# The second attention's first scores and differences in front of the first attention's

### What is the reference?

```python
x = x + _L0_xattn_ref(_layernorm(x), ctx_1024, ...)   # the first attention
x = x + _L0_ffn_ref(_layernorm(x), ...)               # the second attention, then the experts

# in _L0_xattn_ref
sim = jnp.einsum('bhid,bjd->bhij', q, k)
attn = jax.nn.softmax(sim, axis=-1)
out = jnp.einsum('bhij,bjd->bhid', attn, v)
...
ff = xn @ Wff1
h, gate = (ff[..., :FF_INNER], ff[..., FF_INNER:])
out = out + jax.nn.silu(gate) * h @ Wff2

# in _L0_ffn_ref
scores = jnp.einsum('bhqd,bhkd->bhqk', q, k) / jnp.sqrt(jnp.float32(D))
attn = jax.nn.softmax(scores, axis=-1)
o = jnp.einsum('bhqk,bhkd->bhqd', attn, v)
```

### What does the change do?

In the steps that run both attentions, the first tile's scores of the second attention are put in front of those of the first attention on TensorE, and its maximum and differences in front of those of the first on VectorE. On ScalarE the two exponentials of the first tile change places, one in front of the loop and one behind the first `tanh`; in the first step, which has the first attention alone, the exponential stands behind the first `tanh` too.

```diff
@@ ScalarE
                     queries1_in(s, range(K2_AT, HP))
-                    exp1(s, 0)
+                    if s.attn2:
+                        exp2(s, 0)
                 else:
                     values2_in(s)
                 for p in range(TILES):
                     if s.attn1:
                         tanh(s, p)
                         if p == 0:
+                            exp1(s, 0)
                             if s.attn2:
-                                exp2(s, 0)
                                 values2_in(s)
                             keys1_in(s, "V", v1)
@@ VectorE
                 if s.attn2:
                     queries2_in(s)
                 if s.attn1:
-                    scores1_in(s, 0)
                     if s.attn2:
                         scores2_in(s, 0)
+                    scores1_in(s, 0)
                     gate_times(s, 0)
                     sums1(s, 0)
@@ TensorE
+                if s.attn2:
+                    scores2(s, 0)
                 if s.attn1:
                     wait_read(pe, s, "K")
                     scores1(s, 0)
-                if s.attn2:
-                    scores2(s, 0)
                 if not s.attn1:
                     scores2(s, 1)
```

### Where does the old version spend its time?

How to read it: one execution, slowest core, us unless ns; L and a number is a source line. 1 busy time by engine, 2 the same in 40 slices (tenths; PEclk the granted TensorE clock), 3 DMA queues, 4 the chain that set the end, 5 groups by cost and what they waited for, 6 DMA issues and landing times.

```text
span 637.9 us, 18566 instructions
## 1 busy us (share of the span) xinstructions
PE 554.1 (87%) x7401; PEld 430.6 (68%) x7401; DVE 446.7 (70%) x1136; ACT 377.3 (59%) x624; POOL 311.2 (49%) x312
## 2 busy tenths in 40 slices
PE   2788899999999999999999999999999573399994
PEld 1556666777677668676776777676767352399994
DVE  5565398579767976896589469936974664477773
ACT  4465467557646764677467556755772240388881
POOL 6333544256525644563545454535551711277774
PEclk9989999999999999999999999999999786599998
DMA  9570000000000000000000000030000590233330
GB/s 222 133 244 2 2 2 2 2 2 11 26 2 2 20 18 2 2 20 18 2 11 19 9 2 12 19 130 29 12 19 9 154 212 1 83 90 103 91 107 16
DMA packets 25546, 29.64 MB, mean 46 GB/s; under 512 B 5744, under 2 KB 21109, under 8 KB 25473
## 3 DMA queue, kind: packets, MB, share of 16 engines
q1 hardware_dynamic: 22688, 22.26, 13.0%
q0 software_dynamic: 2784, 6.32, 2.9%
HBM read 16.86 MB, written 12.16 MB: 45 GB/s over the span
## 4 chain that ended last, share of the span: by engine, by line
PE 48%; DVE 36%; issue 5%; ACT 4%; POOL 4%; DMA 1%; POOLq 0%; SPq 0%; DVEq 0%; ACTq 0%
PE score L1154 23%; PE shared L1154 20%; DVE max L896 6%; DVE prob L892 5%; DVE max L891 5%; DVE sum L903 4%; DVE prob_even L897 3%; DVE stage L933 3%; DVE stage L897 3%; PE shared L1204 3%; PE shared L1150 2%; DVE tanh_g L941 2%; ACT oT L677 1%; ACT hnT L662 1%; DVE stage L934 1%
## 5 line engine op out<-in xcount | busy, mean ns | idle before, releaser
L502 POOL TENSOR_TENSOR rstd_rows<-var_rows,minus_half 128x8 f32<-128x8 f32 (+1 forms) x16 | 21.5, 1342 | 122.5 <-DVE var_rows L859 68.8
L671 ACT COPY pT<-shared 128x512 f32<-128x512 f32 x128 | 68.8, 593 | 17.8 <-PE shared L1204 17.6
L557 POOL TENSOR_TENSOR ffT<-ffT,tanh_g 128x512 f32<-128x512 f32 x32 | 40.9, 1277 | 51.2 <-DVE tanh_g L941 51.2
L1154 PE MATMUL score<-oT,wo_s 64*128 64x256 f32 x512 | 59.3, 382 | 2.1 <-ACT oT L677 2.1
L550 POOL TENSOR_TENSOR stage<-stage,inv 128x1024 f32<-128x1024 f32 x16 | 30.3, 1895 | 55.7 <-DVE inv L904 55.7
L1154 PEld LDWEIGHTS score<-oT,wo_s 64*128 64x128 f32 x512 | 51.4, 187 | 6.7 <-issue 3.5
L677 ACT COPY oT<-shared 128x512 f32<-128x512 f32 x64 | 34.4, 589 | 31.6 <-PE shared L1154 31.6
L933 DVE RECIPROCAL stage<-shared 128x128 f32<-128x128 f32 x32 | 30.4, 950 | 29.2 <-PE shared L1154 29.2
L736 ACT COPY qT<-shared 128x512 f32<-128x512 f32 x64 | 37.5, 586 | 19.8 <-PE shared L1154 15.6
L896 DVE TENSOR_REDUCE max<-score 128x16 f32<-128x1024 f32 x32 | 38.4, 1201 | 9.5 <-PE score L1154 9.5
L644 POOL DMA_INDIRECT out_x<-qT,token_i x39 | 38.9, 997 | 11.3 <-issue 11.3
(11 more groups left out here) (190 smaller groups left out, 1464.4 us busy)
## 6 DMA issues: line engine op xcount, KB each, us to landing
sorted_in<-filling SPq DMA_DIRECT2D x8, 642.5 KB, 10.1
qT<-sorted_in SPq DMA_DIRECT2D x39, 128.5 KB
expert_all<-in_experts SPq DMA_DIRECT2D x2, 2312.0 KB, 9.8
wo_s<-in_wo SPq DMA_DIRECT2D x2, 512.0 KB, 8.9
out_x<-qT,token_i POOLq DMA_INDIRECT x39
x_s<-in_x SPq DMA_DIRECT2D x2, 256.0 KB, 4.2
expert_all<-in_ctx SPq DMA_DIRECT2D x2, 256.0 KB, 4.6
stage<-in_wq SPq DMA_DIRECT2D x1, 512.0 KB, 3.9
```

Of the source, the lines that this page charges most:

```text
L557: nc.gpsimd.tensor_tensor(ffT[:, p, :], ffT[:, p, :], tanh_g[:], ALU.mult).then_inc(gated_ready, 1)
L671: free(s, name, nc.scalar.copy(to[:, half * HP // 2:(half + 1) * HP // 2, :], take(s, name)[:].rearrange("p (h t) -> p h t", h=HP // 2)))
L1154: return nc.tensor.matmul(to, lhsT, rhs, start=start, stop=stop)
```

### How long did it take before?

| | |
|---|---|
| median of 3 runs | 640.0 us (639.97 to 645.65) |
| the profiled execution | 640.09 us, span 637.9 us |
| mean granted TensorE clock | 0.961 |
| busy: TensorE / VectorE / ScalarE / GpSimd | 87% / 70% / 59% / 49% |
| chain that ended last: TensorE / VectorE / ScalarE / GpSimd | 48% / 36% / 4% / 4% |

### Did it help?

New time over old: 1.0103, so slower.

The changed kernel takes 648.37 us (median of 10 runs, 647.73 to 650.31); the kernel before took 642.62 us in the same comparison (639.67 to 645.73, 10 runs). The ratio, taken over undisturbed runs, is 1.0103, with a 95% interval of 1.0078 to 1.0128; the quotient of these two medians is 1.0089, inside that interval. The change makes the kernel about 1% slower.

A forecast was written before the change was run, and what follows sets the result against it. The prediction took VectorE to bound the kernel where the change acts. Two waits, 0.5 + 0.5 = 1.0 us in seven groups, add 7 us to 640.0: 647.0 us, range 643.8 to 649.5.

The forecast's parts named there:

- Whatever delays VectorE in front of the loop is paid in full: Middle groups' chain: VectorE holds it from 261.59 to 290.2 us, so its delays cost fully in seven groups.
- The first term: Second attention's scores, now first on TensorE, wait for q2X; first maximum at about 262.1 instead of 261.59, 0.5 us per group.
- The second term: First attention's sum: its exponential now begins just as the gating does, so VectorE waits about 0.5 us before the sum.
- Seven times 1.0 us, 7 us: Both waits, 0.5 + 0.5 us, in each of the seven groups that run both attentions: 7 us slower in all.
- a few tenths either way: First group: only its exponential moves behind the tanh, worth a few tenths of a microsecond, gain or loss.

### Why was the prediction right?

It said 647.0 us, in a range of 643.8 to 649.5, slower by over 1%; the median is 648.37 us and the ratio 1.0103. The main cause is that the change puts two waits on VectorE's path in each of the seven steps that run both attentions: for the second attention's first scores, which now stand in front and need VectorE's q2X, and for the first attention's exponential, which now ends too late for the sum behind it. VectorE sets the pace from there to the end of the loop. With both waits taken away (those scores from constant tiles, that sum over probabilities that are there already) a middle step went from 62.25 to 60.85 us, against 60.88 in the kernel before; nothing else in the new order costs time in a step.

- **Whatever delays VectorE in front of the loop is paid in full: right.** Making both operands of the first scores constant shortened a step by 0.79 us, taking away the wait in front of the sum by 0.62, and both together by 1.40, which is their sum within 0.01. With both waits in place, VectorE's delays of 0.75 and 0.62 us add up to 1.37, the whole growth of a step from 60.88 to 62.25. The Trainium skill says in "Trainium Architecture — The Big Picture", in the section "Inside one NeuronCore", that each engine runs its own instruction stream and meets the others only through semaphores. The trace agrees: TensorE stood idle 0.74 us in front of the second attention's scores, with those of the first next in its program.
- **The first term, 0.5 us a step for the wait for q2X: the mechanism was right, the size too small.** The first maximum came 0.75 us later behind the start of q2X. With a constant tile in place of q2X alone all of that went (2.54 us instead of 3.33; it had been 2.57), and so it is VectorE's q2X that is waited for, though the profile names GpSimd. What was mis-sized is the step from the end of q2X to the scores. The prediction put it at 0.03 us; it is 0.06 in the first of the seven steps and 0.26 in the middle ones, and that makes most of the missing quarter of a microsecond.
- **The second term, 0.5 us a step in front of the first sum: right, a little small.** From the start of VectorE's gating (its product with the tanh) to that of the following sum the time was 0.59 us and became 1.21, a difference of 0.62.
- **Seven times 1.0 us, 7 us: it was 9.4.** From the first to the last q2X the profiled execution is 9.39 us longer.
- **The first step, "a few tenths either way": the swap gained about 0.7 us there, and a higher clock some 1 us more.** There the tanh can run while VectorE is still making the differences: in the kernel before with this swap alone it started at 24.39 us, and the differences were ready at 26.08. With the tanh in front, VectorE's gating lost its idle time of 1.61 us, and the first sum came 1.08 us sooner behind the first maximum, in the changed kernel as in the kernel before with this swap alone. Not all of it lasts. The gating of the fourth tile stands 25.73 us behind the first maximum in the kernel before, and 24.99 in the changed kernel with both waits taken away, whose granted clock was the same within 0.01 up to there: 0.74 us for the swap. In the changed kernel itself, whose first step is that of the kernel with both waits taken away, it stands 24.02 us behind: the other 0.97 us go with the granted clock, which between 30 and 40 us was 0.83 there and 0.70 with both waits taken away. As this one first step ran at 0.70, 0.83 and 1.00 in different traces, the higher clock can't be put down to the swap.

The missing quarter of a microsecond in the first term could have been read from the trace of the kernel before. Its step behind the last q2X runs the second attention alone, and so has its scores right behind q2X, as the change puts them:

```profile
502.50 2.04 POOL L543 TENSOR_TENSOR stage<-k2X,own_head 128x512 f32<-128x512 f32 x2 [1.60 <-ACT k2X L724]
503.24 1.90 DVE L976 TENSOR_SCALAR q2X<-shared,own_half,bias_q 128x256 f32<-128x256 f32 x4 [3.66 <-PE shared L1154]
...
505.40 2.00 PE L1154 MATMUL score<-stage,q2X 64*128 64x256 f32 x16 [1.05 <-DVE q2X L976]
...
506.57 1.23 DVE L891 TENSOR_REDUCE max<-score 128x16 f32<-128x1024 f32 x1 [1.43 <-PE score L1154]
```

The scores start 0.26 us behind the end of q2X and the first maximum comes 3.33 us behind its start, as in the middle steps of the changed kernel. Less the 2.57 us of the kernel before's middle steps that is 0.76, and 0.75 was measured.

That the time itself was met within 1.4 us is in part luck. The two terms of a step were 2.4 us too small in seven steps, and the first q2X came 1.35 us earlier (1.71 us less behind the first maximum, of which the swap gave 0.74, and a first maximum 0.36 later): 9.4 - 1.35 is, within 0.1, the 8.1 us of the two profiled spans, against 7 forecast. And the sum started from 640.0 us, where the kernel before measured 642.62 in the comparison (639.67 to 645.73); the medians lie 5.75 us apart.

### What carries over to other kernels?

When two pieces of work change places, ask for each what it waited for in its old place, and what hid that wait: here one engine's 1.16 us of other scores hid the making of q2X, and another engine's passes hid an exponential. On an engine whose work stands without gaps for nearly 30 us, as VectorE's does here, each uncovered wait of half a microsecond is paid in every step. Look in the trace of before for a place where the two instructions already stand in the new order: here it shows the first maximum 3.33 us behind the start of q2X, not 2.57, before anything is built. Measure such waits by the length of a step in the trace, which repeats to a few hundredths, when the whole time scatters by some microseconds.

### What did the runs show of the hardware that had not been expected?

The time from the end of one engine's work to the start of the instruction that waits for it on TensorE is not one number. In the second step of the changed kernel (the first that runs both attentions) the scores start 0.06 us behind the end of q2X:

```profile
74.99 1.90 DVE L977 TENSOR_SCALAR q2X<-shared,own_half,bias_q 128x256 f32<-128x256 f32 x4 [3.66 <-PE shared L1155]
75.47 2.04 POOL L543 TENSOR_TENSOR stage<-k2X,own_head 128x512 f32<-128x512 f32 x2 [0.55 <-ACT k2X L724]
...
76.95 1.14 PE L1155 MATMUL score<-stage,q2X 64*128 64x256 f32 x8 [0.51 <-DVE q2X L977]
```

In the middle steps of the same kernel it is 0.26 us, and 0.15 with a constant tile in place of GpSimd's `kspread`. In the step of the kernel before that runs the second attention alone it is 0.26 us too, with GpSimd's second instruction long done (at 504.54 us, the scores start at 505.40), so it isn't GpSimd that makes up this time there. The middle steps and that step have more waits ahead of the scores in TensorE's program than the second step, and the kernel with constant keys has one fewer; that the number of waits makes the difference fits, but wasn't tried. The Trainium skill, in "Perfetto Trace Analysis", section "Identifying Dependency Chains", says that an instruction which waits for several engines may get instructions of its own for the further waits ahead of it; no run here shows how long one takes. In the second step, too, the scores start 0.56 us before GpSimd's second instruction ends, so they don't wait for it there. The Trainium skill, in "Perfetto Trace Analysis", section "Per-instruction lifecycle: what the profiler-reported window actually captures", says that waiting for a semaphore and its spreading to the engines lie outside the reported windows. The trace agrees: between the windows of q2X and of the scores there were 0.06 to 0.26 us.

The rest of the kernel scatters by more than an edit of this size is worth. Behind the last q2X the eight profiled executions took 133.3 to 137.5 us; the two with a mean granted clock of 0.967 and 0.969 took 133.6 and 133.3, the four with 0.954 to 0.959 took 136.3 to 137.5. This scatter is wide enough for the 1 to 4 us by which the medians with one or both waits taken away lie above what was expected of them (643.31 us instead of 639 with both), while their steps came out as expected within 0.05 us.
